# Four rounds of row scatters under way instead of one, in three layers of a graph network

## The chip, the cores and the metric

The kernel runs on one core of one Trainium2 chip. The metric is the device time of one execution in microseconds (us). The engines are TensorE (PE), VectorE (DVE), ScalarE (ACT), GpSimd (POOL) and the queue of SyncE (SP, in the profile SPq), which issues large transfers. All transfers share 16 DMA engines.

## The reference

Five phases work on one table of 50,000 nodes with 128 float32 features, and on 25,000 edges sorted by destination. Four of them sum rows over edges. Cut to what matters here:

```
h = relu(layernorm(x)); x = x + L0(h)     # by relation        phase REL
h = relu(layernorm(x)); x = x + L1(h)     # attention          phase ATT
h = relu(layernorm(x)); x = x + L2(h)     # two SAGE layers    phases SAGE0, SAGE1
h = relu(layernorm(x)); x = x + L3(h)     # GCN                phase GCN

def sage_mean(x, src, dst, W_self, W_neigh, bias, n):
    s = segment_sum(x[src], dst, n)
    cnt = segment_sum(ones, dst, n)
    return x @ W_self.T + (s / maximum(cnt, 1)) @ W_neigh.T + bias
```

Every phase therefore has an edge part (gather the source rows, transform them, sum those with one destination) and a node part (read every node's row and its sum, combine, write the new row).

## The kernel before, in words

The constants in the code are REL, ATT, SAGE0, SAGE1, GCN = 0 to 4. The edge part of a phase works in 49 rounds (`ROUNDS`) of 4 tiles (`TPR`) of 128 edges. The node part works in 98 groups (`GROUPS`) of 512 nodes: 128 partitions with K = 4 rows each, 132 float32 wide, so 264 KB per transfer.

The diff is about the phases in `CHASED` (SAGE0, SAGE1, GCN). There the edge part leaves its results in SBUF, in `parked`. When all rounds have been gathered and normalised, POOL writes them to the table `sums` in DRAM with `scatter_parked(r)` (L759 to L767): 4 indirect transfers of 128 rows for round r, L764, at the row numbers in `last_i`; numbers beyond the table are dropped. Then `round_landed(r)` (L754 to L757) waits until these 4 have landed and adds 1 to the semaphore `rounds_landed`. So one round is under way at a time. The semaphores are `scattered[0]` and `scattered[1]`, which phase REL also uses for its own scatters (L749).

The node part runs at the same time: it chases the scatters. SP issues for each group g, in this order within a turn of its loop, `load_x` (L616, the node rows, into `ring`), `load_s` (L635, the sums of a group 2 behind, 3 in SAGE1), in SAGE1 `load_x2` (L644, the rows kept from before SAGE0), and `store` (L656). SP's queue is in order, so a wait at L635 also holds back the loads and stores behind it. Before L635 it waits for two things: that one of the 4 ring slots for sums is free, and, in chased phases, that `rounds_landed` has reached `due_i[g]` (L630 to L634): the number of rounds whose first destination is not beyond the group. Destinations are sorted, so about one more round is due for every two groups.

The node part's work on a group goes through the engines with fixed lags. In SAGE0: ACT normalises the rows (L1027), PE transposes them (L1279), ACT copies the result (L1041), PE multiplies (L1296 bias, L1303 weights), DVE adds the sums (L1802), takes moments (L1691, L1698) and scales (L1809, L1816). SAGE1 and GCN let PE add the sums (L1306). At most 4 groups of sums, 8 groups of rows (4 in SAGE1) and 4 output groups (8 in SAGE1) have ring slots.

After a chased phase's last round POOL goes on to the next phase's gathers (L732), which first wait until all groups are stored.

Of the kernel before, what the change touches and what calls it, by code (L numbers as in the profile page):

```python
# [79 lines left out]
def run_steps(eng, stages, total, unroll, ahead=0, behind=0):  # L80

    deepest = max(lag for _, lag in stages)
    low = -(-(deepest + behind) // unroll) * unroll
    high = (total - 1 - ahead) // unroll * unroll

    def turn(it, i=None):
        for stage, lag in stages:
            if i is not None:  # L90
                stage(Step(i, unroll, it - lag))
            elif 0 <= it - lag < total:
                stage(Step(None, 1, it - lag))

    for it in range(low):
        turn(it)
    with eng.Fori(low // unroll, high // unroll) as i:
        for u in range(unroll):
            turn(u, i)
    for it in range(high, total + deepest):  # L100
        turn(it)


def gnn_stack_kernel(nc, x, src, dst, edge_type, w_rel, w_loop, b_loop, w_q, w_k, w_v,
# [24 lines left out]
    TPR = 4  # L129
    TILES = -(-E // P)  # L130
    ROUNDS = TILES // TPR
# [18 lines left out]
    CHASED = [SAGE0, SAGE1, GCN]  # L150
# [10 lines left out]
    with ctx:  # L161
# [3 lines left out]
        def sem(name):  # L165
            return ctx.enter_context(nc.semaphore(name))
# [198 lines left out]
        rounds_landed = Signal(sem("rounds_landed"), 1, 1)  # L365
        parked_ready = Signal(sem("parked_ready"), 1)
        scattered = [Signal(sem(f"scattered{b}"), 16 * TPR) for b in range(2)]

        a_h = Signal(sem("a_h"), 2, 8)
        a_turned = Signal(sem("a_turned"), 2, 4)  # L370
# [56 lines left out]
        def gate(eng):  # L427

            eng.sem_inc(s_gate, 1)

        def parity_first(phase, b):

            return phase * (ROUNDS // 2 + 1 - b)

        def seg_index(phase):
            return SEG_PHASES.index(phase)
# [7 lines left out]
        def normalised_before(phase):  # L444

            return [REL, SAGE0, GCN].index(phase) * ROUNDS
# [5 lines left out]
        def parked_before(phase):  # L452

            return CHASED.index(phase) * ROUNDS
# [221 lines left out]
        def _(pool):  # L676
# [30 lines left out]
            bound = pool.to_reg(N - 1)  # L707
            top = pool.to_reg(PAD)

            for phase in range(5):  # L710
# [41 lines left out]
                            bounds_check=bound, oob_is_err=False).then_inc(scattered[b].sem, 16)  # L752

                def round_landed(r):  # L754
                    b = r % 2
                    pool.wait_ge(scattered[b].sem, (parity_first(seg_index(phase), b) + r // 2 + 1) * 16 * TPR)
                    pool.sem_inc(rounds_landed.sem, 1)  # L757

                def scatter_parked(r):  # L759
                    pool.wait_ge(parked_ready.sem, parked_before(phase) + r + 1)  # L760
                    gate(pool)
                    for j in range(TPR):
                        t = r * TPR + j
                        pool.indirect_dma_start(  # L764
                            out=sums[:, :], out_offset=bass.IndirectOffsetOnAxis(ap=last_i[:, t:t + 1], axis=0),
                            in_=parked[:, t, :], in_offset=None,
                            bounds_check=bound, oob_is_err=False).then_inc(scattered[r % 2].sem, 16)  # L767

                def add_pair(r, q):
                    b = r.mod(DEEP)  # L770
# [12 lines left out]
                if phase == ATT:  # L783

                    nc.gpsimd.memset(earlier[:, :, :], 1.0).then_inc(s_earlier, 1)
                    pool.wait_ge(s_earlier, 1)
                    nc.gpsimd.affine_select(out=earlier[:, :, :], in_=earlier[:, :, :], compare_op=ALU.is_gt, fill=0.0,
                                            base=0, pattern=[[P, 2], [-1, 2 * P]], channel_multiplier=1)\
                        .then_inc(s_earlier, 1)
                    run_steps(pool, [(lambda r: gather(r, range(0, 2)), 0), (lambda r: add_pair(r, 0), 4),  # L790
                                     (lambda r: gather(r, range(2, 4)), 0), (lambda r: add_pair(r, 1), 4)],
                              ROUNDS, GOT, behind=GOT)
                elif phase == REL:

                    run_steps(pool, [(gather, 0), (scatter, 5)], ROUNDS, GOT, behind=GOT)
                else:

                    run_steps(pool, [(gather, 0)], ROUNDS, GOT, behind=GOT)
                    if phase == SAGE1:
                        pool.wait_ge(turned.sem, turned.credit + (seg_index(phase) + 1) * ROUNDS)  # L800
                    else:
                        pool.wait_ge(h_ready.sem, h_ready.credit + normalised_before(phase) + ROUNDS)
                    gate(pool)
                    for r in range(ROUNDS):
                        scatter_parked(r)
                        round_landed(r)

                def fetch_dst(r):
# [1092 lines left out]
```

## Time and profile before

| | us |
|---|---|
| median of 3 runs | 4324.28 (4317.71 to 4336.25) |
| the profiled execution | 4322.21 |
| its span in the trace | 4320.5 |
| POOL busy | 2469.1 (57%) |
| PE busy | 2568.8 (59%) |
| DVE busy | 2494.6 (58%) |
| ACT busy | 1719.3 (40%) |

The busy time is an average over phases with different limits. The page's slices show the scatters from `parked` (L764) in three stretches that begin at 2373, 3087 and 3914 us; the last runs to the end of the span.

### The profile page before, as it was taken

The page shows a single profiled execution, that of the slowest core. Times are in us where ns is not written, and L with a number is a line of the kernel's source. Part 1 is how long each engine was busy: PE and PEld are TensorE (multiplying, and loading weights), DVE is VectorE, ACT ScalarE, POOL GpSimd, SP SyncE. Part 2 cuts the span into 40 slices and gives each one's busy share as a digit, 9 for nine tenths or more (in the row PEclk, how much of TensorE's full clock was granted, in tenths as well). Part 3 has the DMA queues.
Part 4 walks back from the last instruction along what each step waited for, and adds up shares of the span by engine and source line. Part 5 has one row for each costly group of instructions (what it writes and reads, how often), then busy time and mean ns, then how long its engine had stood idle before and what let it go on. Part 6 is the DMA issues. An engine that isn't in the chain of part 4 may idle for free.

```text
span 4320.5 us, 66355 instructions
## 1 busy us (share of the span) xinstructions
PE 2568.8 (59%) x14044; PEld 2037.1 (47%) x14044; DVE 2494.6 (58%) x10828; ACT 1719.3 (40%) x4561; POOL 2469.1 (57%) x2378
## 2 busy tenths in 40 slices
PE   5767767776556666000678776544577772446666
PEld 2333335665455555000567555433466662335666
DVE  5565657777445455587455555533466664446666
ACT  2222225665444444011233655411244443436555
POOL 5665653556788887445555555466544445554444
PEclk9888988999777777555555766666777885668989
DMA  7144435776233333697111676611377772115777
GB/s 273 55 157 163 170 143 174 236 233 210 40 41 41 41 41 39 202 311 248 40 40 36 211 222 214 198 45 45 101 234 240 245 254 62 41 40 158 227 216 223
DMA packets 328229, 638.48 MB, mean 148 GB/s; under 512 B 61072, under 2 KB 89776, under 8 KB 321992
## 3 DMA queue, kind: packets, MB, share of 16 engines
q1 hardware_dynamic: 233406, 501.99, 35.9%
q0 software_dynamic: 90944, 133.85, 13.8%
q10 hardware_dynamic: 3786, 1.65, 0.1%
q14 instruction: 66, 0.54, 0.0%
q8 instruction: 27, 0.44, 0.0%
HBM read 371.35 MB, written 277.50 MB: 150 GB/s over the span
## 4 chain that ended last, share of the span: by engine, by line
DMA 13%; another core or an unknown queue 12%; issue 11%; POOL 10%; ACT 4%; PE 4%; DVE 4%; ACTq 0%; DVEq 0%; POOLq 0%; SPq 0%
DMA sums<-parked,last_i 12%; POOL sums L764 10%; ACT e_h L901 3%; PE bank L1163 2%; DVE out_stats L1691 2%; PE bank L1203 1%; DVE out_mv L1698 1%; ACT out_sd L1066 1%; DVE n_t L1791 1%; PE bank L1193 0%; POOL got L732 0%; ACT parked L939 0%; ACT n_h L1027 0%; PE bank L1134 0%
## 5 line engine op out<-in xcount | busy, mean ns | idle before, releaser
L764 POOL DMA_INDIRECT sums<-parked,last_i x588 | 599.8, 1020 | 682.1 <-DMA sums<-parked,last_i 492.0
L732 POOL DMA_INDIRECT got<-rows,gidx x588 | 603.2, 1026 | 353.4 <-issue 171.3
L1027 ACT ACTIVATE n_h<-ring 128x128 f32<-128x128 f32 x1176 | 483.0, 482 | 149.6 <-DVE ring L1747 52.5
L1306 PE MATMUL bank<-ring,ident 128*128 128x128 f32 x2352 | 508.9, 302 | 0.0
L1173 PE MATMUL bank<-parked 128*128 128x512 f32 x784 | 396.4, 651 | 173.6 <-DVE parked L1565 81.3
L1163 PE MATMUL bank<-ident,e_h 128*128 128x128 f32 x588 | 129.5, 361 | 555.6 <-issue 313.3
L1303 PE MATMUL bank<-w_t,n_ht 128*128 128x128 f32 x1568 | 361.0, 357 | 121.0 <-DMA ring<-sums 117.7
L1279 PE MATMUL bank<-ident,n_h 128*128 128x128 f32 x1176 | 225.5, 323 | 339.6 <-ACT n_h L1027 247.7
L1306 PEld LDWEIGHTS bank<-ring,ident 128*128 128x128 f32 x2352 | 411.0, 219 | 0.0
L1303 PEld LDWEIGHTS bank<-w_t,n_ht 128*128 128x128 f32 x1568 | 290.3, 253 | 187.1 <-DMA ring<-sums 146.2
L1163 PEld LDWEIGHTS bank<-ident,e_h 128*128 128x128 f32 x588 | 93.9, 185 | 600.0 <-issue 501.8
L778 POOL DMA_INDIRECT attsums<-ring,sidx x196 | 312.3, 1594 | 85.8 <-issue 70.3
L1279 PEld LDWEIGHTS bank<-ident,n_h 128*128 128x128 f32 x1176 | 149.5, 161 | 388.7 <-ACT n_h L1027 280.8
L1173 PEld LDWEIGHTS bank<-parked 128*128 128x128 f32 x784 | 155.2, 209 | 350.0 <-issue 273.2
L1535 DVE TENSOR_TENSOR_SCAN eq<-bank,eq,e_ht 128x512 f32<-128x512 f32 x144 | 183.5, 1274 | 228.5 <-ACT e_ht L919 89.2
L749 POOL DMA_INDIRECT sums<-psum_out,sidx x196 | 193.1, 985 | 203.1 <-ACT psum_out L933 139.0
L1565 DVE SCALAR_TENSOR_TENSOR parked<-bank,e_ht 128x512 f32<-128x512 f32 x392 | 242.7, 683 | 104.0 <-issue 82.7
L820 POOL DMA_INDIRECT got<-rows,didx x196 | 196.6, 1003 | 184.7 <-SPq L663 133.0
L1041 ACT ACTIVATE n_ht<-bank 128x512 f32<-128x512 f32 x294 | 175.5, 597 | 298.0 <-PE bank L1279 187.8
L732 POOL DMA_INDIRECT got<-rowsg,gidx x196 | 195.3, 996 | 115.6 <-issue 54.1
L919 ACT ACTIVATE e_ht<-bank 128x512 f32<-128x512 f32 x147 | 87.6, 596 | 422.2 <-remote 336.1
L901 ACT ACTIVATE e_h<-got 128x128 f32<-128x128 f32 x588 | 240.8, 484 | 31.4 <-DMA got<-rows,gidx 15.1
(190 smaller groups left out, 6406.1 us busy)
## 6 DMA issues: line engine op xcount, KB each, us to landing
ring<-sums SPq DMA_DIRECT2D x392, 264.0 KB
ring<-rows SPq DMA_DIRECT2D x392, 264.0 KB
rows<-ring SPq DMA_DIRECT2D x294, 264.0 KB
ring<-attsums SPq DMA_DIRECT2D x98, 264.0 KB
rowsg<-ring SPq DMA_DIRECT2D x98, 264.0 KB
ring<-rowsg SPq DMA_DIRECT2D x98, 264.0 KB
sums<-parked SPq DMA_DIRECT2D x16, 1584.0 KB
attsums<-parked SPq DMA_DIRECT2D x16, 1584.0 KB
```

Of the source, the lines that this page charges most:

```text
L732: pool.indirect_dma_start(out=got[:, b, j, 0:width], out_offset=None, in_=table[:, :], in_offset=bass.IndirectOffsetOnAxis(ap=gidx[:, b, j ...
L764: pool.indirect_dma_start(out=sums[:, :], out_offset=bass.IndirectOffsetOnAxis(ap=last_i[:, t:t + 1], axis=0), in_=parked[:, t, :], in_off ...
L778: pool.indirect_dma_start(out=attsums[:, :], out_offset=bass.IndirectOffsetOnAxis(ap=sidx[:, b, j:j + 1], axis=0), in_=att_out[:, b, j, :] ...
L820: pool.indirect_dma_start(out=got[:, b, j, :], out_offset=None, in_=rows1[:, :], in_offset=bass.IndirectOffsetOnAxis(ap=didx[:, b, j:j + 1 ...
L901: last = nc.scalar.activation(e_h[:, b, j, :], got[:, c, j, 0:D], ACT.Relu, bias=got[:, c, j, COL_C:COL_C + 1], scale=got[:, c, j, COL_A:C ...
L1027: last = nc.scalar.activation(n_h[:, b, k, :], x_data(phase, g)[:, k, :], ACT.Relu, bias=x_col(phase, g, k, COL_C), scale=x_col(phase, g, ...
L1163: last = nc.tensor.transpose(bank[0][:, j * P:(j + 1) * P], rows, ident[:, :])
L1173: last = nc.tensor.matmul(bank[1][:, :], lhsT=w_rel_sb[:, rel, :], rhs=e_htm[:, b, rel, :], start=(rel == 0), stop=(rel == NREL - 1))
L1279: last = nc.tensor.transpose(bank[b][:, k * P:(k + 1) * P], rows, ident[:, :])
L1303: last = nc.tensor.matmul(o, lhsT=n_ht[:, b, k * P:(k + 1) * P], rhs=node_w[phase], start=(bias is None), stop=(not summed and k == K - 1))
L1306: last = nc.tensor.matmul(o, lhsT=ident[:, :], rhs=s_rows(phase, g)[:, k, 0:D], start=False, stop=(bias is None or k == K - 1))
L1565: last = nc.vector.scalar_tensor_tensor(out=e_htm[:, b, rel, :], in0=type_bank[b][:, :], scalar=float(rel), in1=e_ht[:, b, :], op0=ALU.is_ ...
```

## The change

Each round of a chased phase now counts on one of four semaphores of its own, `parked_out[r % 4]`, which no other phase uses. POOL issues rounds 0, 1 and 2 without waiting, and from round 3 on issues round r and then waits for the landing of round r - 3 and publishes it. After the last round it waits for the last three. The target of each wait counts the earlier chased phases' rounds on that semaphore: 13 for semaphore 0, 12 for the others.

```diff
+        parked_out = [Signal(sem(f"parked_out{b}"), 16 * TPR) for b in range(4)]
...
                 def round_landed(r):
-                    b = r % 2
-                    pool.wait_ge(scattered[b].sem, (parity_first(seg_index(phase), b) + r // 2 + 1) * 16 * TPR)
+                    b = r % 4
+                    rounds = ROUNDS // 4 + (1 if b < ROUNDS % 4 else 0)
+                    pool.wait_ge(parked_out[b].sem, (CHASED.index(phase) * rounds + r // 4 + 1) * 16 * TPR)
                     pool.sem_inc(rounds_landed.sem, 1)
...
-                            bounds_check=bound, oob_is_err=False).then_inc(scattered[r % 2].sem, 16)
+                            bounds_check=bound, oob_is_err=False).then_inc(parked_out[r % 4].sem, 16)
...
-                    for r in range(ROUNDS):
+                    for r in range(3):
                         scatter_parked(r)
+                    for r in range(3, ROUNDS):
+                        scatter_parked(r)
+                        round_landed(r - 3)
+                    for r in range(ROUNDS - 3, ROUNDS):
                         round_landed(r)
```

On POOL, at the end of SAGE0's gathers, the scatters stood like this before (`h_ready` and `parked_ready` are the edge part's signals; the wait for a round's landing stands at the next round's first transfer):

```order
L732 DMA got<-rows,gidx 128x132 x3
L764 DMA sums<-parked,last_i 50257x132 [waits h_ready,parked_ready]
L764 DMA sums<-parked,last_i 50257x132 x3
L764 DMA sums<-parked,last_i 50257x132 [waits scattered0,parked_ready]
L764 DMA sums<-parked,last_i 50257x132 x3
L764 DMA sums<-parked,last_i 50257x132 [waits scattered1,parked_ready]
L764 DMA sums<-parked,last_i 50257x132 x3
```

And now, at the same place:

```order
L733 DMA got<-rows,gidx 128x132 x3
L766 DMA sums<-parked,last_i 50257x132 [waits h_ready,parked_ready]
L766 DMA sums<-parked,last_i 50257x132 x3
L766 DMA sums<-parked,last_i 50257x132 [waits parked_ready]
L766 DMA sums<-parked,last_i 50257x132 x3
L766 DMA sums<-parked,last_i 50257x132 [waits parked_ready]
L766 DMA sums<-parked,last_i 50257x132 x3
L766 DMA sums<-parked,last_i 50257x132 [waits parked_ready]
L766 DMA sums<-parked,last_i 50257x132 x3
L766 DMA sums<-parked,last_i 50257x132 [waits parked_out0,parked_ready]
L766 DMA sums<-parked,last_i 50257x132 x3
```

No transfer moved; the first wait for a landing (round 0's) stands behind the 16th transfer instead of the 4th. At the end of the phase, where the gathers of SAGE1 follow, it stood like this before:

```order
L764 DMA sums<-parked,last_i 50257x132 [waits scattered1,parked_ready]
L764 DMA sums<-parked,last_i 50257x132 x3
L732 DMA got<-rowsg,gidx 128x132 [waits scattered0,stored6,stored5,stored7,stored4,gidx_ready,stored3,turned,stored2,stored0,stored1]
L732 DMA got<-rowsg,gidx 128x132 x3
L732 DMA got<-rowsg,gidx 128x132 [waits gidx_ready,turned]
```

And now:

```order
L766 DMA sums<-parked,last_i 50257x132 [waits parked_out0,parked_ready]
L766 DMA sums<-parked,last_i 50257x132 x3
L733 DMA got<-rowsg,gidx 128x132 [waits parked_out1,parked_out2,parked_out3,parked_out0,stored6,stored5,stored7,stored4,gidx_ready,stored3,turned,stored2,stored0,stored1]
L733 DMA got<-rowsg,gidx 128x132 x3
L733 DMA got<-rowsg,gidx 128x132 [waits gidx_ready,turned]
```

Four landings are awaited there instead of one, ahead of the gather that also waits for all stores. The other engines' instructions are the same.

## Rows read from the trace of the kernel before

**Rows 1.** The page's chain that ended last, the shares by line.

```profile
DMA sums<-parked,last_i 12%; POOL sums L764 10%; ACT e_h L901 3%; PE bank L1163 2%; DVE out_stats L1691 2%; PE bank L1203 1%; DVE out_mv L1698 1%; ACT out_sd L1066 1%; DVE n_t L1791 1%; PE bank L1193 0%; POOL got L732 0%; ACT parked L939 0%; ACT n_h L1027 0%; PE bank L1134 0%
```

**Rows 2.** Who SP's queue waited for: total us, times, longest us.

```profile
SPq L635 <- POOLq L757: 1265.7, 125, 343.4
```

**Rows 3.** Timeline of POOL, SAGE0's first rounds: start us, us, instruction [idle before].

```profile
2373.06 1.01 POOL L764 DMA_INDIRECT sums<-parked,last_i  x1 [14.00 <-issue]
...
2388.45 0.97 POOL L764 DMA_INDIRECT sums<-parked,last_i  x1 [0.31 <-issue]
2389.72 0.97 POOL L764 DMA_INDIRECT sums<-parked,last_i  x1 [0.30 <-issue]
2391.00 0.97 POOL L764 DMA_INDIRECT sums<-parked,last_i  x1 [0.30 <-issue]
2394.16 0.97 POOL L764 DMA_INDIRECT sums<-parked,last_i  x1 [2.19 <-DMA sums<-parked,last_i]
```

**Rows 4.** Timeline of POOL, rounds in mid SAGE0 and in mid SAGE1.

```profile
2507.32 0.97 POOL L764 DMA_INDIRECT sums<-parked,last_i  x1 [3.55 <-DMA sums<-parked,last_i]
...
2515.34 0.97 POOL L764 DMA_INDIRECT sums<-parked,last_i  x1 [2.85 <-DMA sums<-parked,last_i]
...
3199.06 1.42 POOL L764 DMA_INDIRECT sums<-parked,last_i  x1 [5.38 <-DMA sums<-parked,last_i]
3200.78 1.23 POOL L764 DMA_INDIRECT sums<-parked,last_i  x1 [0.30 <-issue]
```

**Rows 5.** Timeline of SP: first and last sums load of SAGE0, SAGE1, GCN.

```profile
2379.27 0.33 SPq L635 DMA_DIRECT2D ring<-sums  x1
...
2770.35 0.33 SPq L635 DMA_DIRECT2D ring<-sums  x1
...
2786.51 1.77 SPq L616 DMA_DIRECT2D ring<-rowsg  x4
...
3093.38 0.33 SPq L635 DMA_DIRECT2D ring<-sums  x1
...
3558.11 0.33 SPq L635 DMA_DIRECT2D ring<-sums  x1
...
3920.61 0.33 SPq L635 DMA_DIRECT2D ring<-sums  x1
...
4307.82 0.33 SPq L635 DMA_DIRECT2D ring<-sums  x1
```

**Rows 6.** Windows (REL, ATT, SAGE0, SAGE1, GCN node parts): busy, PEclk, DMA share, GB/s.

```profile
800.00:1000.00 200.00, 150.71 (x1055) 121.17 (x1054) 159.65 (x1053) 131.69 (x351) 119.18 (x150) 0.98 0.79 235
1800.00:2000.00 200.00, 0.00 (x0) 0.00 (x0) 176.85 (x998) 22.83 (x77) 98.08 (x78) 0.50 0.95 311
2400.00:2750.00 350.00, 254.48 (x1122) 186.80 (x1120) 210.98 (x950) 206.72 (x522) 178.32 (x172) 0.70 0.71 222
3100.00:3540.00 440.00, 325.20 (x1904) 276.02 (x1903) 272.75 (x1169) 197.37 (x629) 191.54 (x181) 0.81 0.75 240
3960.00:4260.00 300.00, 201.57 (x1466) 188.00 (x1465) 194.08 (x1101) 172.60 (x439) 144.44 (x149) 0.91 0.73 222
```

**Rows 7.** Groups by line in the windows of REL, SAGE0, SAGE1, GCN: one per node group.

```profile
L1768 DVE SCALAR_TENSOR_TENSOR ring<-bank,ring 128x512 f32<-128x512 f32 x51 | 35.3, 691 | 38.1 <-DMA rows<-ring 20.1 <-remote 14.2 <-issue 2.6
L1041 ACT ACTIVATE n_ht<-bank 128x512 f32<-128x512 f32 x87 | 51.9, 597 | 79.1 <-PE bank L1279 55.6 <-issue 13.8 <-PE bank L1303 7.5
L1038 ACT ACTIVATE n_ht<-bank,ln_b_col,ln_g_col 128x512 f32<-128x512 f32 x91 | 70.7, 777 | 250.2 <-PE bank L1279 208.4 <-remote 19.8 <-PE bank L1306 18.9
L1041 ACT ACTIVATE n_ht<-bank 128x512 f32<-128x512 f32 x74 | 44.2, 597 | 108.6 <-PE bank L1279 52.9 <-remote 51.9 <-issue 3.2
```

**Rows 8.** Timeline of SP: two sums loads in a row, SAGE0, SAGE1, GCN.

```profile
2506.49 0.33 SPq L635 DMA_DIRECT2D ring<-sums  x1
...
2509.37 0.07 SPq L635 DMA_DIRECT2D ring<-sums  x1
...
3208.99 0.33 SPq L635 DMA_DIRECT2D ring<-sums  x1
...
3211.90 0.71 SPq L635 DMA_DIRECT2D ring<-sums  x1
...
4086.46 0.33 SPq L635 DMA_DIRECT2D ring<-sums  x1
...
4089.33 0.03 SPq L635 DMA_DIRECT2D ring<-sums  x1
```

**Rows 9.** The page's costliest groups: the parked scatters.

```profile
L764 POOL DMA_INDIRECT sums<-parked,last_i x588 | 599.8, 1020 | 682.1 <-DMA sums<-parked,last_i 492.0
```

## The prediction

> **What bounds the kernel now.** I read the chain of waits first. Its two largest shares are one pair, the landing of the parked scatters (12% of the span) and their issue on POOL (10%) [rows 1]: in the three chased node parts the end is set by POOL alone, not by the node work. The waits of SP's queue show the other side: it stood 125 times, 1265.7 us in all, at the sums load, waiting for POOL to publish a round [rows 2]. One of the 125 lasted 343.4 us, and it and two like it are the edge parts before each chased phase, so the total is not what can be won; that has to come from the spacing of the groups.
>
> The timeline of POOL gives the two halves of a round. The transfers of a round start 1.27 us apart (2388.45, 2389.72: 0.97 busy and 0.30 between), so issuing four takes 5.1 us. Then POOL stands for the landing: 2.19 us where no node work runs yet [rows 3], 2.85 to 3.55 in the middle of SAGE0, 5.38 in SAGE1 [rows 4]. From 2507.32 to 2515.34 a whole round took 8.0 us. A round feeds about two groups, so this is 4.0 us per group. The 98 sums loads of each phase, 97 spacings, confirm it [rows 5]:
> - SAGE0: 2379.27 to 2770.35, 391.1 us, 4.03 per group; 16.2 more to the next phase's first load.
> - SAGE1: 3093.38 to 3558.11, 464.7 us, 4.79 per group.
> - GCN: 3920.61 to 4307.82, 387.2 us, 3.99 per group; 12.7 more to the end of the span.
>
> **What the change removes.** Nothing of the work: 588 indirect transfers before and after. The wait for a landing now ends a round that was issued 15.3 us (three rounds) earlier, against 2 to 5.4 us that a landing takes, so it should never hold POOL. A round then costs its issue, 5.1 us, or 2.55 us per group. In SAGE1 some issues took 1.23 and 1.42 us [rows 4]; with all four at 1.42 + 0.30 a round would cost 6.9 us or 3.4 per group. Either is below every node pace that I find below, so POOL's scatters stop being the bound, and would be all issued some 250 to 340 us into the phase. What is late next is the node part itself.
>
> **What it adds.** Round 0 is published only after round 3 has been issued. Before, the first sums load went out 6.2 us after the first scatter (2373.06 to 2379.27) [rows 3, 5]. Now it is 16 x 1.27 = 20.3 us, 14.1 later. Behind the waiting sums load stand SP's row loads and stores, and only the first few rows have been loaded, so nothing else is done in that time: 14.1 us lost in each of three phases, 42.3 in all. The bounds are 12 (some loads come early) and 16 (slower issues). The three landings at the end of the phase cost nothing: by then POOL is ahead of the node part, and the next gather waits for the stores anyway. At the end of GCN nothing waits for them but the end of the program, long after they are in.
>
> **The node part's own pace.** The trace does not show a chased phase unhindered, so I bound it from both sides.
>
> The floor by compute: when two groups are due at once, the second sums load follows the first after 2.88 us in SAGE0, 2.91 in SAGE1 and 2.87 in GCN [rows 8]. These are single best cases, each after a rest.
>
> The floor by transfers: the windows hold 87, 91 and 74 groups in 350, 440 and 300 us [rows 6, 7], 4.02, 4.84 and 4.05 us each, at DMA shares of 0.71, 0.75 and 0.73. So a group with its half round of scatters takes 2.86, 3.63 and 2.96 us of all 16 engines. The attention phase's node part, which nothing paces, ran for 200 us at a share of 0.95 and 311 GB/s [rows 6]. At that share the floors are 3.01, 3.82 and 3.11 us. They are above the compute floors.
>
> The upper end: REL's node part is not paced by rounds either, and took 200 / 51 = 3.92 us per group at a share of only 0.79 [rows 6, 7]. There DVE stands 20.1 us in front of L1768 for the stores of earlier groups [rows 7]. In REL the store of group g - 4 is issued only behind the sums load of g + 3, which waits for the product of g - 1, so that handshake costs a transfer's latency in each group. SAGE0 has two more steps of slack there (its output is written three steps after the sums are used), SAGE1 has 8 output slots, and GCN's store stands two steps earlier in SP's loop. I therefore take REL's pace as an upper end and not as the value.
>
> PE could also stop it. In SAGE0 and SAGE1 its granted clock was 0.70 and 0.81, between the two levels of 1.2 and 2.4 GHz [rows 6]; PE was busy 254.48 / 87 = 2.9 and 325.20 / 91 = 3.6 us per group at that mix, 201.57 / 74 = 2.7 in GCN at 0.91. In REL the granted clock was 0.98 with PE busy 75% of the window. So PE's need is just below the transfers' floor, and denser work has not lowered the clock in this trace.
>
> With the two floors this near to each other they add a little. I take 3.2 in SAGE0 and 4.0 in SAGE1, about 5% above the transfer floor, and 3.35 in GCN, where each group's statistics go from DVE to ACT and back before the rows can be normalised.
>
> **The sum.** Saved per phase: 97 x (4.03 - 3.2) = 80.5; 97 x (4.79 - 4.0) = 76.6; 97 x (3.99 - 3.35) = 62.1. Together 219.2, less 42.3 for the later starts, is 176.9 us. From the profiled execution's 4322.2 us that gives 4145.3. It lay 2.1 below the median of the runs, so the prediction is 4147 us. The phases' tails, the edge parts, REL and ATT stay as they are.
>
> **The rivals.**
> - *The node part reaches the transfer floor.* For it: the attention phase held 0.95 for 200 us. Against: it used no PE. Spacings 3.01, 3.82, 3.11: saved 98.9 + 94.1 + 85.4 - 42.3 = 236.1, time 4088. At the compute floors with SAGE1 at 3.6 (PE's own need), 293 us would be saved, 4031, the far end.
> - *Loads and scatters get in each other's way,* and only about half the gain comes: the node part stops for loads that are late, at spacings of 3.6, 4.4, 3.65 (about midway between today's and the transfer floors): saved 41.7 + 37.8 + 33.0 - 42.3 = 70.2, time 4254. For it: the landings get longer where the loads are denser, 2.85 to 3.55 us in SAGE0 and 5.38 in SAGE1 [rows 4], so the two do slow each other on the same engines, and REL did not get beyond a share of 0.79. Against: the share of today has room for both, and a delayed load is in a ring of four. The Trainium skill has a rule that speaks for this rival: its page "DMA: Bandwidth & Descriptors" ("Queues, rings and completion order", on arbitration) says that each DMA engine takes turns between the queues that have work. By that rule the scatter queue, now hardly ever empty, takes turns from SP's loads for as long as scatters are left; it would cost the node part most in the first part of each phase and give it back after, so that by the rule alone the time comes out nearer to the forecast's 4147 than to 4254. The longer landings in SAGE1 agree with the rule; no row shows a backlog of four rounds.
> - *The handshake takes over (slower).* If the way from SP's sums load through a freed ring slot or a landed store costs as much per group as the scatters did, the spacing stays at 4.03, 4.79 and 3.99, and the three later starts remain: 4322.2 + 42.3 + 2.1 = 4367. It decides from the spacing at which 97 groups no longer pay for 14.1 us, 0.145 below today's: 3.88, 4.64, 3.85. REL's 3.92 lies above the first and the last of these. Against it stands the slack counted above, and the pairs.
> - *The change does not do what it says:* some landing takes over 15 us and POOL waits as before. The longest landing wait that these rows show is 5.38 us; this would end near the case before, and I give it no chance of its own.
>
> **How the numbers follow.** Forecast 0.58, transfer floor or better 0.16, half the gain 0.19, no gain or slower 0.07 (0.04 of it slower). About 0.5% (22 us) is what a measurement of this kernel can tell from no change. The forecast's own range is 4110 to 4190 (spacings 0.15 to either side in all phases move it by 44). The range for 8 in 10 reaches into both neighbours: 4065 to 4245. Faster by over 0.5%: 0.93, within it 0.03, slower 0.04.
>
> **What would show it.** In the changed kernel's timeline of POOL the scatters stand 1.27 us apart across round borders and end 250 to 340 us after they begin; the landing idle of 492 us over the three phases [rows 9] is gone from in front of them. The first sums load comes about 20 us after the first scatter. The spacings of the sums loads are near 3.2, 4.0 and 3.35 us, the DMA share in these stretches rises to about 0.9, and SP waits at the sums load for a freed slot (the node engines) and no longer for POOL. It would be wrong if SP still waited mainly for rounds, if the share stayed near 0.75 with no engine near its limit (a handshake), or if PE's granted clock stayed at 0.7 with PE busy throughout.

## The result: slower by 8.7%, not faster by 4%

The changed kernel took 4694.6 us (median of 10 runs, 4688.5 to 4714.4) against 4321.2 (10 runs, 4312.7 to 4336.7): a ratio of 1.087, 95% interval 1.0845 to 1.0889. Forecast were 4147 us and a range of 4065 to 4245. In the profiled execution the span went from 4320.5 to 4698.6 us, 378.1 more. From the first parked scatter of a phase to the next phase's first gather (in GCN to the end of the span) the node parts took 414.2, 493.0 and 406.1 us before and 547.4, 597.8 and 546.4 after. The three differences sum to 378.2: the whole loss lies in the three chased node parts.

The chain that ended last, by engine, of the kernel before, and then the page of the kernel after: the same, the chain by line, and the parked scatters' group. These answer to [rows 1, 9].

```profile
DMA 13%; another core or an unknown queue 12%; issue 11%; POOL 10%; ACT 4%; PE 4%; DVE 4%; ACTq 0%; DVEq 0%; POOLq 0%; SPq 0%
```
```profile
another core or an unknown queue 26%; ACT 10%; issue 9%; PE 6%; DVE 4%; SPq 4%; DMA 1%; ACTq 0%; POOL 0%; DVEq 0%; POOLq 0%
ACT n_h L1033 5%; ACT e_h L907 3%; PE bank L1285 2%; PE bank L1169 2%; SPq L634 1%; DVE out_stats L1697 1%; PE bank L1209 1%; DVE out_mv L1704 1%; SPq L617 1%; SPq L657 1%; ACT out_sd L1072 1%; SPq L645 1%; DVE n_t L1797 1%; SPq L636 1%
L766 POOL DMA_INDIRECT sums<-parked,last_i x588 | 571.9, 973 | 210.5 <-issue 188.8
```

The scatters have left the chain, and the 492 us of waiting for landings are gone. What came instead is "another core or an unknown queue", 12% of the span before and 26% after. The chain names no instruction for it.

The waits of SP's queue, after [rows 2], and the timeline of POOL at SAGE0's start and in its middle [rows 3, 4]:

```profile
SPq L636 <- POOLq L759: 301.4, 1, 301.4
```
```profile
2376.85 1.02 POOL L766 DMA_INDIRECT sums<-parked,last_i  x1 [13.98 <-issue]
...
2383.30 0.97 POOL L766 DMA_INDIRECT sums<-parked,last_i  x1 [0.30 <-issue]
2384.58 0.97 POOL L766 DMA_INDIRECT sums<-parked,last_i  x1 [0.30 <-issue]
...
2499.48 0.97 POOL L766 DMA_INDIRECT sums<-parked,last_i  x1 [0.30 <-issue]
2500.76 0.97 POOL L766 DMA_INDIRECT sums<-parked,last_i  x1 [0.30 <-issue]
```

POOL does what was forecast: 196 transfers 1.28 us apart without a break, 249 us per phase. SP's waits at the sums load that are put down to POOL's publication fell from 125 to one, and that one, 301.4 us, is an edge part. The sums loads on SP, which answer to [rows 5, 8], show what that did:

```profile
2384.19 0.33 SPq L636 DMA_DIRECT2D ring<-sums  x1
...
2439.74 0.00 SPq L636 DMA_DIRECT2D ring<-sums  x1
...
2476.95 0.71 SPq L636 DMA_DIRECT2D ring<-sums  x1
...
2513.41 0.71 SPq L636 DMA_DIRECT2D ring<-sums  x1
...
2697.43 0.33 SPq L636 DMA_DIRECT2D ring<-sums  x1
...
2700.09 0.33 SPq L636 DMA_DIRECT2D ring<-sums  x1
...
2702.98 0.33 SPq L636 DMA_DIRECT2D ring<-sums  x1
```

While scatters are issued, a node group goes by every 36.5 us. Once they have ended, one goes by every 2.7 to 2.9. In 249 us SP issued 10, 7 and 8 sums loads in the three phases; the other 88, 91 and 90 followed at 2.89, 3.41 and 2.95 us each (the first few loads of a phase go out before the slow pace sets in, so the mean spacing of these 10, 7 and 8 is 26.5, 33.6 and 29.6 us). The windows (engines' busy time, granted clock, DMA share, GB/s) of SAGE0, SAGE1 and GCN, each during and after the scatters [rows 6]:

```profile
2450.00:2500.00 50.00, 7.01 (x26) 4.89 (x24) 1.85 (x9) 2.32 (x6) 38.10 (x40) 0.50 0.17 53
2700.00:2750.00 50.00, 36.15 (x230) 26.07 (x229) 44.34 (x194) 40.52 (x106) 0.00 (x0) 1.00 0.90 282
3250.00:3300.00 50.00, 4.62 (x15) 2.99 (x13) 1.35 (x9) 0.00 (x0) 38.10 (x40) 0.50 0.16 51
3500.00:3550.00 50.00, 44.55 (x333) 37.53 (x332) 48.80 (x215) 35.42 (x112) 0.00 (x0) 0.99 0.99 333
4200.00:4250.00 50.00, 5.00 (x20) 4.38 (x20) 0.73 (x7) 2.32 (x6) 38.10 (x40) 0.50 0.13 42
4500.00:4550.00 50.00, 42.96 (x349) 39.08 (x348) 45.70 (x260) 40.01 (x104) 0.00 (x0) 1.00 0.90 280
```

In the first of each pair nothing is busy but POOL, and the DMA engines carry 0.13 to 0.17 of what they can. So it is not the DMA engines that are full. PE's granted clock is 0.50, its lower level (1.2 GHz), and before each burst PE stands idle for 33 us. That level by itself does not cost so much: at 0.51 PE got through 784 records in 200 us in an edge part (e15_gathers_alone, below). The timeline of all engines over somewhat more than one group of SAGE0 shows who waits for whom:

```profile
2472.80 0.69 DVE L1808 TENSOR_TENSOR n_t<-bank,ring 128x512 f32<-128x512 f32 x1 [36.52 <-remote]
...
2484.73 0.60 ACT L1047 ACTIVATE n_ht<-bank 128x512 f32<-128x512 f32 x1 [35.08 <-remote]
...
2486.91 1.11 PE L1285 MATMUL bank<-ident,n_h 128*128 128x128 f32 x4 [33.55 <-ACT n_h L1033]
...
2487.96 0.60 PE L1302 MATMUL bank<-bias_bf,ones_bf 3*128 3x512 bf16 x1
...
2488.49 2.08 PE L1309 MATMUL bank<-w_t,n_ht 128*128 128x128 f32 x8
2509.26 0.69 DVE L1808 TENSOR_TENSOR n_t<-bank,ring 128x512 f32<-128x512 f32 x1 [34.45 <-issue]
...
2521.18 0.60 ACT L1047 ACTIVATE n_ht<-bank 128x512 f32<-128x512 f32 x1 [34.14 <-remote]
...
2523.37 1.12 PE L1285 MATMUL bank<-ident,n_h 128*128 128x128 f32 x4 [32.80 <-issue]
...
2545.80 0.69 DVE L1808 TENSOR_TENSOR n_t<-bank,ring 128x512 f32<-128x512 f32 x1 [34.47 <-remote]
```

DVE's L1808 takes PE's products, ACT's L1047 PE's transposes. PE's records stand in one burst of 3.7 us: four transposes at 2486.91, then nine records of bias and products. But ACT takes those transposes only at 2521.18, 34 us after their records (ACT had written the rows for them just before 2486.91, behind its taking of the transposes before, at 2484.73). The products stand behind them in PE's order, so DVE can't take them at 2509.26 (that was the burst before) but at 2545.80. The results follow each other at an even pace: 24.5 us from transposes taken to products taken (2484.73 to 2509.26, nine records), 11.9 us to the next transposes (four records). ACT's and DVE's own instructions last as long as ever. So PE's results are late, and PE always has some outstanding. The next rows are ACT's taking of the transposes in SAGE1 and in GCN:

```profile
3306.53 0.78 ACT L1044 ACTIVATE n_ht<-bank,ln_b_col,ln_g_col 128x512 f32<-128x512 f32 x1 [58.34 <-issue]
...
3364.89 0.78 ACT L1044 ACTIVATE n_ht<-bank,ln_b_col,ln_g_col 128x512 f32<-128x512 f32 x1 [57.21 <-remote]
...
4207.68 0.60 ACT L1047 ACTIVATE n_ht<-bank 128x512 f32<-128x512 f32 x1 [39.85 <-remote]
...
4263.82 0.60 ACT L1047 ACTIVATE n_ht<-bank 128x512 f32<-128x512 f32 x1 [53.82 <-remote]
```

PE has 13, 21 and 20 matmul records per group in SAGE0, SAGE1 and GCN (a product of a float32 tile leaves two, a transpose one). 36.5 / 13, 58.9 / 21 (mean of the two spacings after 3306.53) and 56.2 / 20 are all 2.81 us (9 and 4 records at that pace are 25.3 and 11.2 us, near the 24.5 and 11.9 above). I call this the crawl: 2.81 us per matmul record, whatever the phase.

### The profile page after: what moved, and what is told of

Read it like the earlier page. It is cut to its first block, busy times and chain, and to the rows that moved or that the text cites. A ratio compares the mean times of both kernels' runs of the same rounds, so it can differ in the third digit from the quotient of the medians.

```text
span 4698.6 us, 66355 instructions
## 1 busy us (share of the span) xinstructions
PE 2433.6 (52%) x14044; PEld 1916.3 (41%) x14044; DVE 2501.1 (53%) x10828; ACT 1710.3 (36%) x4561; POOL 2444.8 (52%) x2378
## 4 chain that ended last, share of the span: by engine, by line
another core or an unknown queue 26%; ACT 10%; issue 9%; PE 6%; DVE 4%; SPq 4%; DMA 1%; ACTq 0%; POOL 0%; DVEq 0%; POOLq 0%
ACT n_h L1033 5%; ACT e_h L907 3%; PE bank L1285 2%; PE bank L1169 2%; SPq L634 1%; DVE out_stats L1697 1%; PE bank L1209 1%; DVE out_mv L1704 1%; SPq L617 1%; SPq L657 1%; ACT out_sd L1072 1%; SPq L645 1%; DVE n_t L1797 1%; SPq L636 1%
## 5 line engine op out<-in xcount | busy, mean ns | idle before, releaser
L766 POOL DMA_INDIRECT sums<-parked,last_i x588 | 571.9, 973 | 210.5 <-issue 188.8
L1285 PE MATMUL bank<-ident,n_h 128*128 128x128 f32 x1176 | 203.0, 298 | 683.0 <-ACT n_h L1033 584.5
L1312 PE MATMUL bank<-ring,ident 128*128 128x128 f32 x2352 | 471.8, 282 | 50.3 <-issue 50.1
L1285 PEld LDWEIGHTS bank<-ident,n_h 128*128 128x128 f32 x1176 | 130.7, 146 | 740.9 <-ACT n_h L1033 634.6
L1047 ACT ACTIVATE n_ht<-bank 128x512 f32<-128x512 f32 x294 | 175.6, 597 | 684.3 <-remote 470.3
L1312 PEld LDWEIGHTS bank<-ring,ident 128*128 128x128 f32 x2352 | 372.5, 199 | 48.1 <-issue 48.1
L1309 PE MATMUL bank<-w_t,n_ht 128*128 128x128 f32 x1568 | 292.3, 301 | 74.1 <-DMA ring<-sums 54.7
L1309 PEld LDWEIGHTS bank<-w_t,n_ht 128*128 128x128 f32 x1568 | 228.1, 202 | 130.4 <-DMA ring<-sums 80.2
```

The lines of the kernel that those rows point to most:

```text
L766: pool.indirect_dma_start(out=sums[:, :], out_offset=bass.IndirectOffsetOnAxis(ap=last_i[:, t:t + 1], axis=0), in_=parked[:, t, :], in_off ...
L1285: last = nc.tensor.transpose(bank[b][:, k * P:(k + 1) * P], rows, ident[:, :])
L1309: last = nc.tensor.matmul(o, lhsT=n_ht[:, b, k * P:(k + 1) * P], rhs=node_w[phase], start=(bias is None), stop=(not summed and k == K - 1))
L1312: last = nc.tensor.matmul(o, lhsT=ident[:, :], rhs=s_rows(phase, g)[:, k, 0:D], start=False, stop=(bias is None or k == K - 1))
```

## The experiments

Three theories: **A**, POOL issuing indirect transfers without a break makes PE crawl; **B**, the number of transfers outstanding slows the rest down; **C**, rounds published three behind starve SP. e1 to e12 and e16 were run once each. They are compared with one run of the kernel before on the same chip, and that run itself lay between 4285 and 4332 us, so a difference of less than about 1% between two of them says little.

**Fewer outstanding, a clear between, three landings, late publication only.** The edits, in the loop over rounds:

```
e1_two:    scatter_parked(r); round_landed(r - 1)
e2_memset: scatter_parked(r); 2 x { memset(scratch[128 x 1536]); wait for it }; round_landed(r - 3)
e3_three:  scatter_parked(r); wait: first 3 of round r's 4 landed; round_landed(r - 3)
e4_late:   scatter_parked(r); wait: all 4 of round r landed; round_landed(r - 3)
```

> Two rounds under way instead of four, landings awaited one round behind; nothing else is changed. Theory A (an unbroken run of indirect transfers on POOL makes TensorE crawl at 2.8 us per matmul): POOL's pause of 2.2 us after each round of before is gone here just as in the kernel after if a round lands while the next is issued, so the crawl stays and the time is near 4695 us. Theory B (the number of transfers outstanding is what hurts): at most 8 instead of 16 are outstanding, so the three stretches shrink and the time lies clearly under 4600, toward 4320 or below. Theory C (rounds published three behind starve SP's loads of the sums): one behind instead of three, a gain of two rounds per phase, 3 x 10.2 = 31 us, so about 4664.

> Four rounds under way as in the kernel after, and behind each round's four transfers POOL clears a scratch tile twice (128 x 1536 floats each) and waits for each of the two to end. So POOL's queue of transfers pauses, while the engine is busy. Theory A in the form that the stream of transfers has to pause: the crawl goes and the time falls to 4320 or under it. Theory A in the form that the engine has to be idle: the crawl stays, and the time is 4695 plus or minus 30 us. Theory B (transfers outstanding): with pauses of over 2 us all of them have landed, so here too the crawl goes. Theory C: near 4695.

> POOL waits behind each round for the first three of its four transfers to land, issues the next round with the fourth still under way, and publishes rounds three behind as the kernel after does (the fourth transfer has a semaphore of its own). The pause is about one issue (1.27 us) shorter than that of before. Theory A: a short pause of 0.9 to 2 us per round is there, so the crawl goes if that pause is long enough: 4290 to 4340 us, else it is near 4695. Theory B: one transfer is outstanding across the round's end, no crawl, 4290 to 4340. Theory C: near 4695, since the publication is as late.

> One round under way as in before (POOL waits for all four transfers of the round just issued), but rounds are published three behind the issue as in the kernel after. Theories A and B: no crawl, and only the late publication costs: three rounds of 6.4 us in each of three phases at the start at most, 3 x 19 = 58 us, so 4320 to 4380. Theory C (late publication is what costs the 370 us): near 4695.

Measured: e1_two 4654 us, e2_memset 4373, e3_three 4194, e4_late 4332, against 4285 for the kernel before on that chip (nine later runs of it there gave 4309 to 4331). e1_two crawls as the kernel after does (SAGE0: 22.9 us per group while scatters are issued) with half the rounds under way. B is in trouble. e4_late is as late with its rounds as the kernel after and doesn't crawl; its first sums load comes 22.1 us after the first scatter against 6.2, three times 15.9 or 48 us, and it lost 47. That the two agree is partly luck: its node parts differ from those of before by +44, -18 and +26 us, and two runs of one kernel differ by nearly as much. In any case C explains some 50 us and not 370. e2_memset puts clears between the runs of transfers and has no crawl either (4.48 us per group), so POOL need not be idle, it must only stop issuing transfers. Its gap of 3.8 us costs time of its own. e3_three, with a gap of about 2.4 us, beats the kernel before by 2%.

**How long a break, how long a run.** e5_first2 and e6_first1 wait for the first two and the first one of a round's four transfers where e3_three waits for three; e7_runs8 waits as e3_three does, but only behind every second round; e8_behind1 is e3_three with `round_landed(r - 1)`.

> POOL waits behind each round for the first two of its four transfers instead of three; all else as in e3_three. The pause there was 2.4 us per round of 5.1; here it should be one issue shorter, 1.1 us. If any pause lets TensorE go on, the period falls from 7.6 to 6.2 us, 49 rounds in three phases at 1.3 us: up to 190 us less where POOL is the bound, so 4100 to 4190 us. If the pause must have a length (theory A with a threshold between 0.3 and 2.4 us), some or all of the crawl is back: over 4250.

> POOL waits behind each round for the first of its four transfers only. A transfer lands some 3.5 us after its issue (before waits 3.3 to 3.6 us behind the last), and the other three take 3.8 us to issue, so the wait is nearly or wholly met when it comes and no pause is left. Theory A: the crawl is back in full, 4600 to 4700 us. Theory B (number outstanding): at most 4 to 7 transfers are under way against 4 in before, so little or no crawl: under 4300.

> As e3_three, but POOL waits (for three of four) only behind every second round, so that runs of eight transfers, 10.2 us, are followed by one pause of 2.4 us. It tells how long a run may be. In the kernel after TensorE still went at its pace in the first run of four and crawled from the second on. If the crawl sets in after a run of about 5 us, TensorE has 5 + 2.4 of 12.6 us at its pace, 59%, against all of it in e3_three: the node parts become slower, 4250 to 4450. If it takes more than eight transfers to set in, POOL's period is 6.3 us per round instead of 7.6 and the time is 4000 to 4150.

> As e3_three, but rounds are published one behind the issue instead of three (theory C by itself, with the pauses in place). Each sums load is due two rounds of 7.6 us earlier: where POOL is the bound, the last loads of a phase are not held by rounds that come late at its end but the chased start is, so a gain between 0 and 3 x 15 = 46 us: 4150 to 4195 against 4194 for e3_three. If publication was worth nothing it is the same within 15 us.

Measured, with 4332 for the kernel before: e5_first2 4579, e6_first1 4673, e7_runs8 4556, e8_behind1 4219. B falls: in e6_first1 at most seven are under way and the crawl is there in full. The DMA packets of the two kernels say the same: counted in order, 32 to a scatter, the last one ended 1.9 us after the scatter's record began in the kernel after and 3.4 us in the kernel before (medians in SAGE0), so fewer transfers are outstanding in the crawl than without it. For e5_first2 I had expected a gap of 1.1 us; the windows of its SAGE0 show why it had none:

```profile
2400.00:2450.00 50.00, 10.97 (x39) 7.79 (x39) 4.46 (x20) 6.29 (x16) 36.20 (x38) 0.50 0.36 115
2450.00:2500.00 50.00, 3.65 (x13) 2.59 (x13) 2.41 (x11) 2.32 (x6) 38.10 (x40) 0.50 0.19 59
```

Forty transfers in 50 us leave no gap. When PE crawls, SP loads little, so scatters land at once, the wait is met when POOL comes to it, and the crawl keeps itself up. e5_first2's own SAGE1 is the counterpart: there the same waits left gaps of 1.3 to 1.4 us (medians), 52 sums loads went out among the scatters instead of 7, and the node part took 485.5 us, less than the 493.0 of the kernel before. A wait for landings makes a break only as long as the traffic makes landings slow. e7_runs8 (runs of eight) is in between in SAGE0, 9.2 us per group, and crawls in full in GCN, 28.6; its 4556 us lie beyond the 4250 to 4450 that I had expected. In its timeline of POOL each row is the first transfer of a run:

```profile
2499.85 0.97 POOL L774 DMA_INDIRECT sums<-parked,last_i  x1 [2.07 <-issue]
...
2510.69 0.97 POOL L774 DMA_INDIRECT sums<-parked,last_i  x1 [0.93 <-issue]
```

e8_behind1 missed its range too (4150 to 4195, or as e3_three). Against the run of before on its chip it is at 0.974, e3_three at 0.979, and their node parts took 1217 and 1226 us: these two runs can't tell what earlier publication is worth.

**Breaks that don't hang on landings.** After each run POOL clears a tile and waits for that: e9_tiny 128 x 16 behind four transfers, e10_tiny_two the same behind two, e11_middle 128 x 1024 behind four; all with four rounds under way, as in the kernel after:

```
+    if j % EVERY == EVERY - 1:
+        nc.gpsimd.memset(scratch[:, :], 0.0).then_inc(s_other, 1)
+        pool.wait_ge(s_other, (CHASED.index(phase) * TILES + t + 1) // EVERY)
```

> The kernel after (four rounds under way, published three behind), and behind each round's four transfers POOL clears a scratch tile of 128 x 16 floats and waits for that. It gives a pause that doesn't depend on when transfers land: in e2_memset the two tiles of 1536 floats took 2.83 us and the gap was 0.9 us longer than they, so here about 1.0 us where the normal gap is 0.3 us. If the crawl goes with any regular pause after four transfers: period about 6.0 us per round, 4100 to 4180. If a pause has to be about 2 us or more: over 4400, like e5_first2 and e7_runs8.

> As e9_tiny with the tiny clear behind every second transfer: the share of time in pauses doubles, the run between pauses halves to 2.5 us, the period of a round is about 6.7 us. If the length of the run is what decides, this is without a crawl even where e9_tiny has one: 4130 to 4200. If the length of one pause decides, it is as slow as e9_tiny with a crawl, over 4400.

> As e9_tiny with a scratch tile of 128 x 1024 floats (about 0.95 us): a gap of 1.9 us behind every round, between e9_tiny and the 2.4 us of e3_three; period 6.9 us per round. If 1.9 us is enough: 4150 to 4200, and less than e3_three by up to 49 x 0.7 x 3 = 100 us if POOL still bounds the node parts. If not, over 4300.

Measured, with 4297 for the kernel before: 4235, 4188 and 4151 us. This settles B (POOL is never made to wait for a landing before three more rounds are out) and gives the sizes. With a gap of 1.1 us behind four, SAGE0 ran at 3.77 us per group, but GCN still at 5.84 while scatters were issued. With 1.9 us, 3.64 and 3.66. I had expected a threshold, all or nothing; it is gradual, and GCN needs more break than SAGE0. In e10_tiny_two the clear in the middle of a round leaves a gap of only 0.40 us where the unbroken stream has 0.30, the one at its end 1.07; GCN went from e9_tiny's 5.84 to 4.81 us per group by that.

**Gathers too.** e12_gathers is e8_behind1 with the 128 x 16 clear behind every four gathers in the edge parts of all three phases; e15_gathers_alone is the kernel before with nothing but that, in SAGE0 and GCN:

```
+    if phase in (SAGE0, GCN):
+        nc.gpsimd.memset(tiny[:, :], 0.0).then_inc(other.sem, 1)
+        pool.wait_ge(other.sem, other.after(r, (0 if phase == SAGE0 else 1) * ROUNDS))
```

> As e8_behind1, and in the edge parts of SAGE0, SAGE1 and GCN POOL clears a scratch tile of 128 x 16 floats behind each round's four gathers and waits for it. In those parts POOL issues 29 to 34 gathers per 50 us, in unbroken runs of over 20, and waits for ACT and PE between them. Theory A for gathers too: TensorE crawls there as well until POOL runs out of free buffers, and the short pauses make these parts faster: 4217 less 20 to 100 us. If only scatters do it: POOL has 147 x 0.7 = 103 us more to do, of which the edge part of SAGE1, where it is nearest to its bound, loses up to 34: 4217 to 4260.

> The kernel before, with nothing but the tiny clear behind every four gathers in the edge parts of SAGE0 and GCN. If an unbroken run of gathers slows TensorE as one of scatters does: 23 + 25 us less as between e8_behind1 and e12_gathers, about 1.1% faster than before. If not: 98 x 0.7 = 69 us more for POOL, of which its waits for ACT take most: 0 to 0.5% slower.

e12_gathers took 4149 us (before: 4297); the edge parts, first to last gather, were 321, 286 and 322 us in e8_behind1 and are 298, 297 and 297 here, so SAGE1's lost by it. e15_gathers_alone was timed: ratio 0.988, 0.985 to 0.991; its edge parts went from 324 and 322 to 298 and 297, 51 us, and 1.2% of 4324 is 51. More work for POOL made the kernel faster, by less than 2% but clear of the noise. The windows of SAGE0's edge part, the kernel before and e15_gathers_alone:

```profile
2100.00:2300.00 200.00, 150.85 (x718) 133.32 (x718) 100.90 (x204) 61.86 (x146) 118.77 (x120) 0.58 0.18 40
```
```profile
2100.00:2300.00 200.00, 171.94 (x784) 153.72 (x782) 113.64 (x229) 72.42 (x161) 133.67 (x163) 0.51 0.20 44
```

PE got through 784 records instead of 718. And the "unknown queue" share of the chain went with it: 12% in the kernel before, 4% in e15_gathers_alone, none in e12_gathers.

```profile
POOL 18%; issue 13%; DMA 13%; DVE 5%; another core or an unknown queue 4%; ACT 2%; PE 2%; POOLq 0%; SPq 0%; DVEq 0%; ACTq 0%
```

So that share of the kernel before was there to be read as the same thing. Two pieces of its chain at the start of SAGE1, where POOL issued 28 gathers without a break (2787.30 to 2822.48):

```profile
2800.55 15.31 another core or an unknown queue
...
2815.91 11.35 another core or an unknown queue
```

**Each matmul or each hand-off.** e16_fewer is the kernel after with the products that add the sums left out in GCN (`if summed and phase != GCN:`); its output lacks the sums there.

> The kernel after, with the four matmuls per node group that add the sums left out in GCN (16 matmuls per group instead of 20; its output lacks the sums there). While scatters are issued in GCN the kernel after takes 56.2 us per group; 2.81 us per matmul held for SAGE0 (13), SAGE1 (21) and GCN (20). If it is each matmul that is late: 45.0 us per group. If it is each hand-off between engines (their number is unchanged): 56 us.

The timeline of ACT in GCN of e16_fewer:

```profile
4234.95 0.60 ACT L1047 ACTIVATE n_ht<-bank 128x512 f32<-128x512 f32 x1 [31.39 <-remote]
...
4268.69 0.60 ACT L1047 ACTIVATE n_ht<-bank 128x512 f32<-128x512 f32 x1 [31.42 <-remote]
```

33.7 us per group, which neither number of the expectation gave. It had counted each product left out as one matmul where it leaves two records: 12 remain of 20, and 12 x 2.81 = 33.7. So it is each matmul, and the hand-offs between engines, whose number had not changed, cost nothing that shows.

**The breaks together, timed.** e13_both has e11_middle's clear, `round_landed(r - 1)` and e15's edit; e14_both_two is the same with 128 x 512 behind every two scatters; e17_gathers_two is e14_both_two with the tiny clear behind every two gathers (and one more semaphore increment of POOL behind each); e18_behind3 is e14_both_two with `round_landed(r - 3)`.

> The clear of 128 x 1024 floats behind every four scatters (e11_middle), rounds published one behind the issue, and a clear of 128 x 16 floats behind every four gathers in the edge parts of SAGE0 and GCN (not SAGE1, whose edge part went from 286 to 297 us with it, while the others went from 321 to 298 and from 322 to 297). By these: e11_middle's 4151, less 18 + 18 us for the two edge parts (316 and 315 there against 298), less up to 15 for the earlier publication: 4100 to 4125 us, 4.0 to 4.6% under the kernel before on the same chip. If gathers don't matter (the gain of e12_gathers was chance): near 4150.

> As e13_both, with a clear of 128 x 512 floats behind every two scatters instead of one of 1024 behind four: as long in clears, but two more gaps of some 0.9 us, a period of about 7.9 us per round instead of 6.9, and runs of two. If the share of time in pauses still limits TensorE: as fast as e13_both or faster, 4080 to 4125. If POOL's period is the limit by now: 49 x 1.0 us in up to three phases more, 4150 to 4260.

> As e14_both_two (4063 us, 0.9408 of before), with the tiny clear of the edge parts of SAGE0 and GCN behind every two gathers instead of four. Scatters gained 1.1% by runs of two. If the edge parts are still held by POOL's runs: 298 us becomes 280 to 290, ratio 0.934 to 0.938. If they are at TensorE's own bound now (busy 240 of 280 us in SAGE0's edge part at a clock of 0.51 once the clears are in): ratio 0.939 to 0.943.

> As e14_both_two with rounds published three behind the issue as in the kernel after: the price of late publication alone, with no crawl beside it. Theory C: each phase's first loads are due two rounds of 7 us later, 3 x 14 = 42 us, ratio 0.950. If the loads have slack, or the node part catches up within the phase: under 10 us, ratio 0.939 to 0.943.

| kernel | median us | ratio to before | 95% interval |
|---|---|---|---|
| e13_both | 4118.4 | 0.952 | 0.949 to 0.955 |
| e14_both_two | 4063.1 | 0.941 | 0.938 to 0.944 |
| e17_gathers_two | 4135.3 | 0.956 | 0.954 to 0.959 |
| e18_behind3 | 4091.6 | 0.948 | 0.945 to 0.950 |

e14_both_two beats both kernels: 5.9% under before, 13% under after. Its scatters take as long as e13_both's (340, 355 and 335 us against 339, 354 and 329), so at the same pace of POOL the shorter runs alone make PE faster: 3.52, 3.72 and 3.47 us per group against 3.67, 3.97 and 3.82. At 3.5 to 3.6 us of POOL for two transfers the node parts of e14_both_two go at POOL's pace: from 2450 to 2650 us SP waited for rounds 18 times, 21.9 us in all, in e13_both once, 0.4 us. e17_gathers_two shows the other side, and missed both of its forecasts: a break costs POOL 0.7 us, and the edge parts of SAGE0 and GCN went from 299 and 298 to 334 and 332 us, 49 breaks of 0.7. With a break behind every four gathers POOL already waited for no other engine there but once (2 us), so these parts were POOL's own, and every further break was paid in full. e18_behind3 is the price of publishing two rounds later, without a crawl: 0.0067 of 4320 us, 29 us, with some 17 to either side by the two intervals; it agrees with C's 42.

The node parts beside each other, from the profiled executions (us per group while scatters are issued, and the three node parts together):

| kernel | run | gap behind it, us (median) | SAGE0, GCN | node parts |
|---|---|---|---|---|
| after | unbroken | none | 26.5, 29.6 | 1692 |
| e1_two | unbroken | none | 22.9, 28.9 | 1680 |
| e5_first2 | unbroken (SAGE1: 4) | none (SAGE1: 1.4) | 19.8, 25.2 | 1570 |
| e7_runs8 | 8 | 0.9 | 9.2, 28.6 | 1555 |
| before | 4 | 3.1 | 4.08, 4.04 | 1313 |
| e9_tiny | 4 | 1.1 | 3.77, 5.84 | 1264 |
| e3_three | 4 | 2.4 | 3.82, 3.71 | 1226 |
| e13_both | 4 | 1.9 | 3.67, 3.82 | 1170 |
| e14_both_two | 2 | 0.8 and 1.5 by turns | 3.52, 3.47 | 1117 |

## Why the prediction was wrong

**What failed is the step from "POOL's scatters stop being the bound" to "what is late next is the node part itself".** It took the node part's pace to be independent of POOL's and asked only what else could hold it: transfers, PE's clock, a handshake. None of them did: it was PE, but for another reason than its clock. The wait that was removed was also the only break in POOL's stream, and the break is what let PE work. All of my bounds for the pace came from stretches that had such breaks or no transfers of POOL's at all: the pairs of sums loads, the attention phase and REL. That POOL's issue could cost PE anything was in no term, and not in the range. The spacings of 3.2, 4.0 and 3.35 us were 36.5, 58.9 and 56.2 while scatters were issued, and the three node parts took 378 us more instead of 177 less.

**POOL's own part was right**: 1.28 us apart across round borders, 249 us per phase (forecast about 250), the landing idle gone.

**The node part's own time per group was put too high.** With no scatters beside it it was 2.89, 3.41 and 2.95 us per group; forecast were 3.2, 4.0 and 3.35. With scatters beside it e14_both_two reached 3.52, 3.72 and 3.47, but there POOL sets the pace again, so no run shows the node part's own pace beside scatters. Nor does any show what the change alone would be worth without the crawl: e14_both_two's 4063 us have the breaks among the gathers in them.

**The later starts were sized wrongly for this kernel.** The first sums load came 7.3 us after the first scatter (2376.85 to 2384.19), not 20.3. The publication of round 0 stands behind the issue of sixteen transfers in the program, and came when the records of only six had begun: POOL's program runs well ahead of its records. Where POOL waits in each round it cannot run so far ahead: in e4_late the first load came 22.1 us after the first scatter, though that holds waits which the term of 20.3 us did not. So the term, 14.1 us for each phase's start, was mis-sized: the first loads came 1.1 us later than before (7.3 against 6.2).

**The rivals.** "Loads and scatters get in each other's way" had the right place and the wrong means: the DMA share is 0.17 and scatters land sooner than before (1.9 against 3.4 us). The slower rival, a handshake, would have shown a spacing like before's, not nine times that. The Trainium skill's rule on arbitration ("DMA: Bandwidth & Descriptors", "Queues, rings and completion order"), which the prediction weighed, doesn't reach it: at a share of 0.13 to 0.17 hardly anything is queued for the DMA engines to take turns with. The Trainium skill's page "SBUF — State Buffer" ("SBUF: two separate sides") says that TensorE never waits for another engine's port to SBUF, and that where two engines do meet, it is GpSimd and VectorE. If so, the lateness of PE has another way in. The trace bears out that DVE keeps its durations (L1808 0.69 us in the crawl); no run here shows the way in.

**What stays open.** The runs show when the crawl comes and what it costs, not through what it comes. In each kernel without it POOL both paused and let its queue run empty, since each break was a wait; I have no run with a pause and a full queue, so I cannot say which of the two PE needs. (e6_first1, whose wait leaves at most three transfers of a round behind it but no pause, crawls; e10_tiny_two's waits with a gap of 0.40 us help.) PE's records are in a burst while its results are late, so whether the matmuls are executed or only reported late is open too. SP's sums loads in the crawl also mostly take 0.71 us (17 of 25), where nearly all of those after the scatters take 0.33.

## What to carry to other kernels

Before taking a wait out of POOL's stream of indirect transfers, look at what PE does while that stream runs without a break: if the chain names an unknown queue there, and a small break among the transfers makes that share go, the wait is doing PE a service. In this kernel it paid to keep runs of such transfers short (two to four) where PE works beside them, with a break of one to two microseconds that doesn't depend on landings, and the break counts as POOL time: it pays until POOL is the bound, as in e17_gathers_two. Bounds for a pace have to come from a stretch in which the changed engine already behaves as it will after the change.

## What the hardware did that I had not expected

- POOL's indirect transfers, scatters and gathers, issued without a break, make PE late. Beside scatters it is 2.81 us per matmul record (13, 21, 20 and 12 records per group: 36.5, 58.9, 56.2 and 33.7 us), at a DMA share of 0.13 to 0.17; beside gathers no pace per record was measured. In SAGE0 it begins within 8 us of the first scatter (at 2392.70 DVE has stood 7.67 us for products recorded from 2381.75 on) and it ends with the scatters. ACT and DVE are not slowed.
- A clear of 128 x 16 floats (0.12 us, with a gap of 1.1 us in all) behind four transfers ends most of it: 26.5 to 3.77 us per group in SAGE0, 29.6 to 5.84 in GCN.
- POOL's program ran at least ten transfers ahead of their records (publication behind the 16th issue, six records begun, 7.3 us after the first).
- Once nothing of POOL's is beside them, SP's loads and stores ran at a DMA share of 0.99 and 333 GB/s in SAGE1, with PE's granted clock at 0.99, of the 2.4 GHz level.
